# A set's even rows in one PSUM bank, its odd rows in the other

### What does this kernel compute?

```python
def _gn(v, G=32, eps=1e-05):
    B_, C_, H_, W_ = v.shape
    g = v.reshape(B_, G, C_ // G, H_, W_)
    m = jnp.mean(g, axis=(2, 3, 4), keepdims=True)
    s = jnp.var(g, axis=(2, 3, 4), keepdims=True)
    return ((g - m) / jnp.sqrt(s + eps)).reshape(v.shape)

def _L0_conv_ref(x, w, gamma, beta, mean, var):
    fact = gamma * jax.lax.rsqrt(var + EPS)
    ws = w * fact[:, None, None, None]
    delta = jnp.max(jnp.abs(ws), axis=(1, 2, 3), keepdims=True) / QMAX
    wq = _quant_ste(ws, delta)               # 8-bit steps of delta
    y = conv(x, wq, 3x3, stride 1, padding 1)
    bias = beta - mean * fact
    y = y + round(bias / delta) * delta
    return jnp.where(y >= 0, y, SLOPE * y)   # SLOPE 0.125

x = x + _L0_conv_ref(_gn(x), w, gamma, beta, mean, var)   # x: 32 x 128 x 56 x 56, f32
```

### Which lines change?

The 9 even rows of a set now lie together in bank 0 of `rows`, and the 9 odd rows in bank 1. Each of the two row forms is 6 matmuls of 504 columns into one bank, where it was 6 matmuls of 280 and 6 of 224 columns that wrote every second row of both banks. `mix` has the same order, so `mix_half` writes contiguous rows. The pixels in `xt` stay in image order, so the last addition (on VectorE or GpSimd) reads and writes them by alternate rows. `rows_done` counts twice per set. The halves of the last set are now its even and its odd rows, so it is stored by one transfer after both halves, where it was two transfers, one after each.

```diff
         def unit_pixels(u):
             i, _ = UNITS[u]
             lo, hi = rows_of(u)
+            if is_set(u):
+                return image_rows(i)[:, lo:hi, :].rearrange("p (r b) w -> p b r w", b=BANKS)
             return xt[:, i, lo * W:hi * W].rearrange("p (b n) -> p b n", b=BANKS)
...
-            for b in range(BANKS):
-                lo = rows_of(U - 2)[0] + b * PAIRS
-                sp.wait_ge(late_out, b + 1)
-                sp.dma_start(out_d[B - 1, :, lo * W:(lo + PAIRS) * W],
-                             xt[:, B - 1, lo * W:(lo + PAIRS) * W]).then_inc(x_out, 16)
+            lo, hi = rows_of(U - 2)
+            sp.wait_ge(late_out, BANKS)
+            sp.dma_start(out_d[B - 1, :, lo * W:hi * W], xt[:, B - 1, lo * W:hi * W]).then_inc(x_out, 16)
...
-                by_row = mix[:, k % 2, :].rearrange("p (r m w) -> p r m w", m=2, w=W)
-                stepped = mid[k % 2][:, 1, 0:PAIRS * W].rearrange("p (r w) -> p r w", w=W)
+                stepped = mid[k % 2][:, 1, 0:PAIRS * W]
...
-                dve.scalar_tensor_tensor(by_row[:, :, n, :], stepped, (fscale, nfscale)[n][:, :], form1[:, k % 2, :, :],
+                dve.scalar_tensor_tensor(mix[:, k % 2, n, :], stepped, (fscale, nfscale)[n][:, :], form1[:, k % 2, :, :].rearrange("p r w -> p (r w)"),
                                          ALU.mult, ALU.add).then_inc(mix_ok, 1)
...
-            dve.wait_ge(rows_done, k + 1)
             dve.wait_ge(mix_ok, 2 * (k + 1))
             for b in range(BANKS):
-                dve.scalar_tensor_tensor(y[:, b, :], y[:, b, :], fscale[:, :], shares[:, b, :], ALU.mult,
-                                         ALU.add).then_inc(late_joined, 1)
+                flat = rows[(U - 2) % 2][:, b, 0:PAIRS * W]
+                dve.wait_ge(rows_done, BANKS * k + b + 1)
+                dve.scalar_tensor_tensor(flat, flat, fscale[:, :], mix[:, k % 2, b, :], ALU.mult, ALU.add).then_inc(late_joined, 1)
...
                 for odd, m in ((0, 0), (1, 3)):
-                    for b in range(BANKS):
-                        p0, p1 = ((PAIRS * (b + n) - odd + 1) // 2 for n in range(2))
-                        at = 2 * p0 + odd - b * PAIRS
-                        to = rows[u % 2][:, b, 0:PAIRS * W].rearrange("p (r w) -> p r w", w=W)[:, at:PAIRS:2, :]
-                        for dx in range(3):
-                            for n, part in enumerate(parts):
-                                ins = pe.matmul(to, wF[:, dx, m, :], part[:, 2 * p0 + odd:2 * p1 + odd - 1:2, dx:dx + W],
-                                                start=(dx == 0 and n == 0), stop=(dx == 2 and n == 1))
-                ins.then_inc(rows_done, 1)
+                    for dx in range(3):
+                        for n, part in enumerate(parts):
+                            ins = pe.matmul(rows[u % 2][:, odd, 0:PAIRS * W], wF[:, dx, m, :], part[:, odd:SROWS:2, dx:dx + W],
+                                            start=(dx == 0 and n == 0), stop=(dx == 2 and n == 1))
+                    ins.then_inc(rows_done, 1)
```

More of the change, by code:

```diff
@@ L148, in conv_block @@
         branch = sb("branch", [P, len(POOL_SETS), SROWS * W])
-        mix = sb("mix", [P, 2, SROWS * W])
+        mix = sb("mix", [P, 2, BANKS, PAIRS * W])
         unused = sb("unused", [P, HW])
@@ L294, in unit_psum @@
             lo, hi = rows_of(u)
-            return rows[u % 2][:, :, 0:(hi - lo) // BANKS * W]
+            y = rows[u % 2][:, :, 0:(hi - lo) // BANKS * W]
+            return y.rearrange("p b (r w) -> p b r w", w=W) if is_set(u) else y
         def last_rows(b):
@@ L357, in _ @@
                 sp.dma_start(out_d[B - 1, :, lo * W:hi * W], xt[:, B - 1, lo * W:hi * W]).then_inc(x_out, 16)
-            sp.wait_ge(x_out, 16 * (U - 2 + 2 * BANKS))
+            sp.wait_ge(x_out, 16 * (U - 1 + BANKS))
         @block.gpsimd
@@ L402, in add_pooled @@
                 gp.wait_ge(branch_ok, POOL_SETS.index(k) + 1)
-                gp.tensor_tensor(unit_pixels(u), unit_pixels(u), branch[:, POOL_SETS.index(k), :].rearrange("p (b n) -> p b n", b=BANKS),
+                gp.tensor_tensor(unit_pixels(u), unit_pixels(u), branch[:, POOL_SETS.index(k), :].rearrange("p (b r w) -> p b r w", b=BANKS, w=W),
                                  ALU.add).then_inc(pool_out, 1)
@@ L495, in bend_set @@
                 if by_pool(u):
-                    act.activation(branch[:, POOL_SETS.index(k), :].rearrange("p (b n) -> p b n", b=BANKS), unit_psum(u),
+                    act.activation(branch[:, POOL_SETS.index(k), :].rearrange("p (b r w) -> p b r w", b=BANKS, w=W), unit_psum(u),
                                    ACT.Prelu, alpha=SLOPE).then_inc(branch_ok, 1)
@@ L501, in bend_half @@
             def bend_half(b):
-                y = unit_psum(U - 2)[:, b, :]
+                y = rows[(U - 2) % 2][:, b, 0:PAIRS * W]
                 act.wait_ge(late_joined, b + 1)
@@ L512, in set_head @@
                 if k >= RING:
-                    act.wait_ge(rows_done, k - RING + 1)
+                    act.wait_ge(rows_done, BANKS * (k - RING + 1))
                 act.activation(words(phead, u), pairs[:, k % RING, :, :], ACT.Copy, scale=scale[:, i, :]).then_inc(phead_ok, 1)
@@ L676, in join @@
                 k = set_no(u)
-                y = unit_psum(u)
-                dve.wait_ge(rows_done, k + 1)
+                y = rows[u % 2][:, :, 0:PAIRS * W]
+                dve.wait_ge(rows_done, BANKS * (k + 1))
                 dve.wait_ge(mix_ok, 2 * (k + 1))
-                dve.scalar_tensor_tensor(y, y, fscale[:, :], mix[:, k % 2, :].rearrange("p (b n) -> p b n", b=BANKS),
+                dve.scalar_tensor_tensor(y, y, fscale[:, :], mix[:, k % 2, :, :],
                                          ALU.mult, ALU.add).then_inc(joined, 1)
@@ L791, in _ @@
             here, y = unit_pixels(U - 2), unit_psum(U - 2)
-            shares = mix[:, k % 2, :].rearrange("p (b n) -> p b n", b=BANKS)
-            dve.wait_ge(rows_done, k + 1)
             dve.wait_ge(mix_ok, 2 * (k + 1))
             for b in range(BANKS):
-                dve.scalar_tensor_tensor(y[:, b, :], y[:, b, :], fscale[:, :], shares[:, b, :], ALU.mult,
-                                         ALU.add).then_inc(late_joined, 1)
+                flat = rows[(U - 2) % 2][:, b, 0:PAIRS * W]
+                dve.wait_ge(rows_done, BANKS * k + b + 1)
+                dve.scalar_tensor_tensor(flat, flat, fscale[:, :], mix[:, k % 2, b, :], ALU.mult, ALU.add).then_inc(late_joined, 1)
             for b in range(BANKS):
                 dve.wait_ge(late_bent, b + 1)
-                dve.tensor_tensor(here[:, b, :], y[:, b, :], here[:, b, :], ALU.add).then_inc(late_out, 1)
+                dve.tensor_tensor(here[:, b, :, :], y[:, b, :, :], here[:, b, :, :], ALU.add).then_inc(late_out, 1)
             for b in range(BANKS):
```

### What does the profiler show before the change?

One profiled execution on the slowest core, in us unless ns is written; L12 is line 12 of the kernel. 1 busy time (PEld: TensorE's weight loads), 2 busy tenths in 40 slices (PEclk: granted clock), 3 DMA queues, 4 the chain that ended last, 5 costly groups with the idle time before them and its releaser, 6 DMA issues.

```text
span 103.9 us, 2073 instructions; the slowest of 8 cores (102.9 to 103.9 us)
## 1 busy us (share of the span) xinstructions
PE 88.4 (85%) x654; PEld 63.4 (61%) x654; DVE 78.2 (75%) x117; ACT 74.3 (71%) x100; POOL 54.0 (52%) x40
## 2 busy tenths in 40 slices
PE   0009876599999999999998999999999999899960
PEld 0009752378866668857884777488748865648550
DVE  4683974988999778976799399858894951992980
ACT  2346474787999598799898989998889519906160
POOL 5220293039999369206922399298026998133500
PEclk9999999769999999999999999999999999999999
DMA  1979999998120304015001700340034000420165
GB/s 23 279 155 294 327 319 322 333 328 286 47 110 0 117 0 199 0 75 235 0 0 37 276 5 3 157 159 0 0 149 163 0 0 6 199 110 0 65 255 188
DMA packets 3898, 13.56 MB, mean 131 GB/s; under 512 B 432, under 2 KB 1072, under 8 KB 3504
## 3 DMA queue, kind: packets, MB, share of 16 engines
q1 hardware_dynamic: 3888, 13.44, 38.4%
HBM read 7.01 MB, written 6.42 MB: 129 GB/s over the span
## 4 chain that ended last, share of the span: by engine, by line
PE 59%; DVE 9%; issue 8%; DMA 8%; POOL 6%; ACT 6%; SPq 1%; DVEq 0%; ACTq 0%; POOLq 0%
PE rows L873 27%; PE rows L926 15%; PE mid L911 15%; DMA xt<-in_x 8%; POOL pairs L393 3%; DVE stats L706 2%; DVE prest L658 2%; POOL pairs L390 2%; ACT phead L514 2%; PE mid L811 1%; DVE pairs L651 1%; ACT unused L451 1%; ACT rows L499 1%; ACT xn L488 1%; DVE wclip L729 1%
## 5 line engine op out<-in xcount | busy, mean ns | idle before, releaser
L873 PE MATMUL rows<-head,wT 128*128 128x280 f16 (+2 forms) x144 | 36.5, 291 | 2.1 <-DVE rest L759 2.1
L873 PE MATMUL rows<-rest,wT 128*128 128x280 f16 (+2 forms) x144 | 36.3, 291 | 0.0
L390 POOL TENSOR_TENSOR pairs<-xt 128x1008 f32<-128x1008 f32 x8 | 20.7, 2593 | 11.1 <-DVE wclip L729 6.1
L658 DVE SCALAR_TENSOR_TENSOR prest<-pairs,scale,phead 128x2016 f16<-128x2016 f32 x8 | 22.8, 2849 | 3.4 <-ACT phead L514 3.4
L926 PE MATMUL rows<-phead,wF 128*128 128x280 f16 (+1 forms) x96 | 21.6, 272 | 0.0
L926 PE MATMUL rows<-prest,wF 128*128 128x280 f16 (+1 forms) x96 | 21.6, 272 | 0.0
L911 PE MATMUL mid<-phead,wF 128*128 128x504 f16 x48 | 18.1, 377 | 0.8 <-issue 0.5
L873 PEld LDWEIGHTS rows<-head,wT 128*128 128x128 f16 x144 | 14.6, 101 | 6.8 <-issue 2.8
L911 PE MATMUL mid<-prest,wF 128*128 128x504 f16 x48 | 18.1, 377 | 0.0
L514 ACT ACTIVATE phead<-pairs,scale 128x2016 f16<-128x2016 f32 x8 | 15.8, 1974 | 3.0 <-POOL pairs L393 2.5
L318 POOL TENSOR_TENSOR rest<-xn,head 128x616 f16<-128x616 f32 x6 | 8.0, 1328 | 18.1 <-ACT xn L488 18.1
(11 more groups left out here) (99 smaller groups left out, 113.9 us busy)
## 6 DMA issues: line engine op xcount, KB each, us to landing
xt<-in_x SPq DMA_DIRECT2D x3, 1568.0 KB, 18.4
out<-xt SPq DMA_DIRECT2D x7, 504.0 KB, 2.9
out<-xt SPq DMA_DIRECT2D x7, 280.0 KB, 2.2
xt<-in_x SPq DMA_DIRECT2D x2, 392.0 KB, 9.1
xt<-in_x SPq DMA_DIRECT2D x1, 588.0 KB, 7.8
out<-xt SPq DMA_DIRECT2D x2, 252.0 KB, 2.7
packed<-in_weights SPq DMA_DIRECT2D x1, 290.0 KB, 4.1
packed<-in_weights SPq DMA_DIRECT2D x1, 288.0 KB, 4.1
```

The costliest lines, as they stand in the source:

```text
L390: gp.tensor_tensor(pairs[:, k % RING, 0:SROWS, :].rearrange("p r w -> p (r w)"), xt[:, i, (lo - 1) * W:(hi - 1) * W], xt[:, i, (lo + 1) * ...
L658: dve.scalar_tensor_tensor(words(prest, u), pairs[:, k % RING, :, :], scale[:, i, :], words(phead, u), ALU.mult, ALU.subtract).then_inc(pr ...
L873: ins = pe.matmul(rows[u % 2][:, b, 0:r1 * W - r0 * W], wT[:, tap, :], part[:, e % 2, r0 + dy:r1 + dy, dx:dx + W], start=(tap == 0 and par ...
```

### How fast was the old version?

| what | value |
|---|---|
| time, median of 3 runs (lowest to highest) | 105.0 us (104.73 to 105.26) |
| time of the profiled execution | 105.45 us |
| its span on the slowest core | 103.9 us |
| TensorE matmul busy | 88.4 us (85%) |
| VectorE, ScalarE, GpSimd busy | 78.2, 74.3, 54.0 us |
| chain that ended last: matmuls of the edges, of `rows`, of `mid` | 27%, 15%, 15% of the span |

### Did it help?

Run time stayed within half a per cent, up by 0.45%.

The changed kernel is slower by about half a per cent: the ratio of its times to those of the kernel before is 1.0045, with a 95% interval of 1.0023 to 1.0066. The medians of the compared executions are 105.45 us (13 executions) and 104.97 us (15); executions in which some cores ran at a lower clock are left out of both. The profiled execution took 105.22 us, with a span of 103.6 us on the slowest core.

A forecast was written before the change was run, and what follows sets the result against it. The prediction took the chain of waits to lie on TensorE from 19 to 70 us and again from 90.6 us; -0.48 us (matmuls) and +0.3 us (late store) gave about -0.2 us, so 104.8 us, range 104.2 to 105.4 us.

The forecast's parts named there:

- The gain of the matmuls: Row matmuls on TensorE: 2.58 us in place of 2.66 us a set, 0.08 us less for six sets, 0.48 us.
- The additions by alternate rows: GpSimd's and VectorE's last-stage additions: about 0.2 us more on a GpSimd addition of which nothing on the chain waits.
- The way that the prediction named for a slower result: Alternate-row additions disturb the last image's preparation, returning the whole TensorE gain: 105.5 us; slower by over 0.5% had 0.14.
- The late store: Last set's store at the kernel's end: begins some 0.65 us later in one transfer, estimated to end 0.3 us later.
- the length of the stretch: Last 784 KB of stores at the end: 2.0 us needed even at 400 GB/s, where it took 2.25 us.
- The sum: Whole kernel: -0.48 us from matmuls plus 0.3 us from the late store, about -0.2 us.

### Why was the prediction wrong?

The prediction was 104.8 us, in a range of 104.2 to 105.4 us, from a gain of 0.48 us in the matmuls and a loss of 0.3 us in the last stores. Measured were 105.45 us against 104.97 us before: a loss of 0.45%, where a gain was forecast, and just outside the range. It had given 0.60 to a change within 0.5%, where this falls, and 0.14 to a larger loss. Both terms were of the right sign and the wrong size.

**The main cause.** The change makes the last set's store one transfer that waits for both halves, where the kernel before sent the first half while the second was still being added. That made the kernel slower: with this store alone in the kernel before, it took 105.67 us against 105.27 us (ratio 1.0055, interval 1.002 to 1.0091), and the whole change has 1.0045 (1.0023 to 1.0066). The time between the end of the last addition and the end of the span rose from 2.43 to 3.17 us in the median of the eight cores. With the last set put back to its old form and all else changed it was 2.56 us, and the ratio 1.001 (0.998 to 1.0039).

**The gain of the matmuls, forecast as 0.48 us: wrong in its size.** The prediction took 2.58 us for 12 matmuls of 504 columns from the forms that write `mid`, against 2.66 us for the 24 shorter ones: 0.08 us a set, for six sets. The changed matmuls took 2.64 us, 0.02 us less a set; from the second edge to the group mean (the small matmul that starts the last image's preparation), with five sets on the way, the chain was 0.09 us shorter. The failed step is the comparison: the matmuls taken as a measure read consecutive rows, and those of the row forms read every second row, before and after the change. With consecutive rows read in the row forms of the changed kernel, and nothing else altered, they took 2.58 us. So three quarters of the difference that the prediction credited to longer matmuls belonged to the read of alternate rows, which the change keeps. Halving the number of the matmuls and writing contiguous rows were worth 0.02 us a set together: the weight loads' busy time fell from 63.4 to 53.9 us, but they ran beside the matmuls already.

**The additions by alternate rows: right.** They were to cost little, and cost nothing: 1202 ns after and 1204 ns before on VectorE, 2.32 us on GpSimd in both. The way that the prediction named for a slower result, that these additions run into the last image's preparation and return the matmuls' gain, did not happen: from the group mean to the last addition it is 30.71 us in both traces. The slower result came without it; that the prediction named 105.5 us for this way, close to the 105.45 us measured, is luck.

**The late store, forecast as a loss of 0.3 us: right in its mechanism, too small in its size.** The start of the last 784 KB was forecast 0.65 us later, and against the last addition it came 0.7 us later. The failed step is the length of the stretch: the forecast let it shorten from 2.25 to 2.0 us, at 400 GB/s, without a row that shows this rate over the whole of it. (Even so its own figures give 0.65 - 0.25 = 0.4 us, and not 0.3.) It lasted about 2.2 us in both profiles, and over the eight cores its median went from 2.36 to 2.25 us, some 360 GB/s. So most or all of the delay came through: 0.56 us on the slowest cores of the two profiles, 0.7 us between the medians of the cores. Two stores that both waited for the second half, in the kernel before, lost it as well (ratio 1.008, interval 1.0049 to 1.0112), so it is the delay of the first half and not the size of the transfer.

**The sum.** In place of -0.48 + 0.3 = -0.2 us it is about -0.1 + 0.56 = +0.46 us on the profiled cores, and -0.1 + 0.7 = +0.6 us with the medians of the cores. The medians of the times differ by 0.48 us (105.45 and 104.97 us), and the interval of the ratio runs from 0.24 to 0.69 us of loss, so both fit. The first term was forecast four to five times too large, the second at about half of what was measured, and together they turned the sign.

### What carries over to other kernels?

At the end of a kernel the stores are a stage of their own: when the last transfers form one unbroken stretch, the time is set by when that stretch may start, and a layout that lets the first half leave only with the second pays most of the wait (0.56 of 0.7 us here, on the slowest cores), however little it changes in the computing engines. When a row of the profile is taken as the price of a new instruction, see that it reads its operands as the new one will, not only that it has the same number of columns. And two matmuls merged into one of the same columns brought little here, 0.02 us a set, with the weight loads already hidden behind the matmuls.

### What did the runs show of the hardware?

Alternate rows of the f16 moving operand (rows of 56 elements, every second one) cost a matmul of 504 columns about 5 ns: 2.64 us for 12 of them is 220 ns each, against 215 ns (2.58 us) with consecutive rows. Writing every second row of a PSUM bank, as the 24 matmuls before did, cost little: the 24 together took 2.66 us, only 0.02 us more than the 12 that write contiguously and read the same alternate rows, and no run separates it from what their larger number costs.

Additions in f32 by alternate rows of 56 elements cost nothing beside contiguous ones: 1202 against 1204 ns for 1008 elements on VectorE (with one operand in PSUM), 2.32 us in both on GpSimd (both operands in SBUF).
